# The low parts of two probability tiles per image, subtracted by GpSimd in place of VectorE

## The diff under test

The subtraction that makes `probs_low` leaves VectorE's `split_parts` and stands in GpSimd's list, one before and one after the `f_parts` of the next image. The inverse norm of the image before follows the first of them, and `parts_f` runs one image later in the list than it did. TensorE's `attend` waits for the low part by a semaphore of its own.

```diff
+            def low_part(b, t):
+                n = SPLIT.index(t)
+                pool.wait_ge(high_ready, split_count(b, t))
+                nc.gpsimd.tensor_tensor(probs_low[n][:, :], probs[t][:, :], probs_high[n][:, :].bitcast(F32),
+                                        ALU.subtract).then_inc(low_ready, 1)
...
             for b in range(B):
-                if b == 0:
-                    parts_f(1)
-                if b + 2 < B:
-                    parts_f(b + 2)
-
...
+                low_part(b, SPLIT[0])
+                if b > 0:
+                    invert_norm(b - 1)
+                if b < L:
+                    parts_f(b + 1)
+                low_part(b, SPLIT[1])
+            invert_norm(L)
...
                 nc.vector.tensor_scalar(v_high[n][:, :], values[par][:, t, :], rinv[:, t:t + 1], None,
                                         ALU.mult).then_inc(vh_ready, 1)
-                dve.wait_ge(high_ready, split_count(b, t))
-                nc.vector.tensor_tensor(probs_low[n][:, :], probs[t][:, :], probs_high[n][:, :].bitcast(F32),
-                                        ALU.subtract).then_inc(low_ready, 1)
                 dve.wait_ge(vh_ready, split_count(b, t))
...
             def attend(b, t, after=None, halves_apart=False):
                 if t in SPLIT:
                     pe.wait_ge(vl_ready, split_count(b, t))
+                    pe.wait_ge(low_ready, split_count(b, t))
```

More of the change, by code:

```diff
@@ L267, in parts_f, with invert_norm @@
                                             fg_neg[0:KP, halves[h]].bitcast(F32), ALU.add).then_inc(f_ready, 1)
[L270 to L274, removed]
-                if b == 0:
-                    parts_f(1)
-                if b + 2 < B:
-                    parts_f(b + 2)
+            def low_part(b, t):
[3 more added lines that the diff above has]
+                                        ALU.subtract).then_inc(low_ready, 1)
+            def invert_norm(b):
                 if b < L:
@@ L290, in _ @@
                                         ALU.pow).then_inc(rnorm_ready, 1)
+            pool.wait_ge(neg_ready, H)
+            pool.wait_ge(zeros_set, 4)
+            nc.gpsimd.tensor_tensor(f_parts[0][0:KP, halves[1]], fg32[0:KP, halves[1]],
+                                    fg_neg[0:KP, halves[1]].bitcast(F32), ALU.add).then_inc(f_ready, 1)
+            for b in range(B):
+                low_part(b, SPLIT[0])
[5 more added lines that the diff above has]
+            invert_norm(L)
             pool.wait_ge(table_in, 1)
```

## The program it belongs to

```python
xf = x.reshape(B, Cc, N)                      # 8, 128, 1024
x_f = einsum('oc,bcn->bon', Wf, xf) + bf      # 16 rows
x_g = einsum('oc,bcn->bon', Wg, xf) + bg
x_h = einsum('oc,bcn->bon', Wh, xf) + bh      # 128 rows
beta = softmax(einsum('bci,bcj->bij', x_f, x_g), axis=-1)
x = x + gamma[0] * einsum('bci,bij->bcj', x_h, beta)
...
x_n = x_flat / maximum(norm(x_flat, axis=2), 1e-12)
cos = einsum('bcn,bdn->cd', x_n, x_n) / B
_, idx = top_k(-abs(cos).T, 4)                # each channel's partners
...                                           # mean, variance and scaling over them
```

## The kernel as it stood

| | |
|---|---|
| timed runs, median of 3 (lowest to highest) | 214.68 us (214.36 to 214.85) |
| profiled execution, span from first to last instruction | 211.9 us |
| TensorE (PE) busy | 186.4 us, 88% |
| VectorE (DVE) busy | 173.7 us, 82% |
| ScalarE (ACT) busy | 143.9 us, 68% |
| GpSimd (POOL) busy | 34.3 us, 16% |
| PE share of the chain that ended last | 71% |
| DVE share of that chain | 13% |

### One profiled run, no edit

One profiled execution on the slowest core, in us unless ns is written; L12 is line 12 of the kernel. 1 busy time (PEld: TensorE's weight loads), 2 busy tenths in 40 slices (PEclk: granted clock), 3 DMA queues, 4 the chain that ended last, 5 costly groups with the idle time before them and its releaser, 6 DMA issues.

```text
span 211.9 us, 2596 instructions
## 1 busy us (share of the span) xinstructions
PE 186.4 (88%) x727; PEld 115.2 (54%) x727; DVE 173.7 (82%) x317; ACT 143.9 (68%) x256; POOL 34.3 (16%) x39
## 2 busy tenths in 40 slices
PE   7669979999999999999999999999999999983100
PEld 3435546465765676466756675657465756462000
DVE  6588989979898889979797979887988898766660
ACT  2548976799379955995499658984799378740320
POOL 0200210034003400160007100520034001001400
PEclk9999999999999999999999999999999999997555
DMA  6240002500060007000520052002200020000198
GB/s 207 89 162 0 0 0 100 203 0 0 39 257 3 0 0 292 6 0 3 205 94 0 0 186 111 0 0 99 99 0 0 3 99 0 0 0 0 53 403 336
DMA packets 4904, 16.16 MB, mean 76 GB/s; under 512 B 544, under 2 KB 672, under 8 KB 4896
## 3 DMA queue, kind: packets, MB, share of 16 engines
q1 hardware_dynamic: 4320, 14.68, 18.4%
q10 hardware_dynamic: 576, 1.38, 1.7%
HBM read 4.52 MB, written 4.19 MB: 41 GB/s over the span
## 4 chain that ended last, share of the span: by engine, by line
PE 71%; DVE 13%; ACT 6%; issue 5%; POOL 1%; DVEq 0%; ACTq 0%; POOLq 0%
PE o_ps L636 40%; PE s_ps L617 11%; PE w_ps L611 6%; PE w_ps L606 6%; DVE nmax L404 3%; PE w_ps L651 3%; ACT probs L318 3%; PE w_ps L645 2%; PE o_ps L603 2%; DVE y_all L596 1%; DVE probs_low L418 1%; DVE g_parts L427 1%; DVE y_cur L447 1%; ACT probs_high L324 1%; DVE values L435 1%
## 5 line engine op out<-in xcount | busy, mean ns | idle before, releaser
L318 ACT ACTIVATE probs<-s_ps,nmax 128x1024 f32<-128x1024 f32 x64 | 70.9, 1108 | 40.5 <-DVE nmax L404 40.5
L636 PE MATMUL o_ps<-probs,vnorm 128*128 128x512 f32 x192 | 90.2, 594 | 0.5 <-DVE y_cur L447 0.5
L404 DVE TENSOR_REDUCE nmax<-s_ps 128x1 f32<-128x1024 f32 x64 | 77.9, 1218 | 10.2 <-PE s_ps L617 9.8
L617 PE MATMUL s_ps<-g_parts,f_parts 128*128 128x512 f32 x128 | 51.6, 485 | 4.6 <-ACT probs L318 2.3
L636 PEld LDWEIGHTS o_ps<-probs,vnorm 128*128 128x128 f32 x192 | 35.3, 189 | 28.8 <-issue 23.2
L266 POOL TENSOR_TENSOR f_parts<-fg,fg_neg 64x512 fp32r<-64x512 f32 x14 | 24.0, 1713 | 122.1 <-ACT fg_neg L311 122.1
L617 PEld LDWEIGHTS s_ps<-g_parts,f_parts 128*128 128x128 f32 x128 | 21.2, 190 | 20.7 <-issue 14.0
L418 DVE TENSOR_TENSOR probs_low<-probs,probs_high 128x1024 fp32r<-128x1024 f32 x16 | 19.5, 1221 | 1.3 <-ACT probs_high L324 1.2
L427 DVE TENSOR_TENSOR g_parts<-fg,fg_neg 64x512 fp32r<-64x512 f32 x16 | 13.9, 871 | 6.6 <-ACT fg_neg L311 6.5
L335 ACT ACTIVATE vnorm<-values,rinv 128x128 f32<-128x128 f32 x48 | 18.8, 391 | 0.0
L611 PEld LDWEIGHTS w_ps<-wd,x_cur 128*128 128x128 f32 x112 | 14.7, 192 | 6.7 <-issue 6.7
(11 more groups left out here) (90 smaller groups left out, 165.7 us busy)
## 6 DMA issues: line engine op xcount, KB each, us to landing
x_all<-x_dram SPq DMA_DIRECT2D x7, 512.0 KB, 4.0
x_cur<-x_all SPq DMA_DIRECT2D x7, 512.0 KB, 3.2
y_all<-y_cur SPq DMA_DIRECT2D x7, 512.0 KB, 2.9
out_dram<-y_all SPq DMA_DIRECT2D x5, 512.0 KB, 5.8
out_dram<-y_all ACTq DMA_DIRECT2D x2, 512.0 KB, 4.1
x_all<-x_dram SPq DMA_DIRECT2D x2, 256.0 KB, 3.7
out_dram<-y_all SPq DMA_DIRECT2D x2, 256.0 KB, 2.2
wd<-wide_dram ACTq DMA_DIRECT2D x1, 256.0 KB, 4.3
```

What stands on the lines that cost most here:

```text
L318: nc.scalar.activation(probs[t][:, :], s_ps[t % 2][:, :], ACT.Exp, bias=nmax[:, t:t + 1], accum_out=rsum[:, t:t + 1]).then_inc(exp_done, 1)
L404: nc.vector.reduce_max(nmax[:, t:t + 1], s_ps[t % 2][:, :], AX_X, negate=True).then_inc(max_ready, 1)
L617: last = nc.tensor.matmul(s_ps[t % 2][:, h], f_parts[par][:, t * P:(t + 1) * P], g_parts[par][:, h], start=True, stop=True)
L636: last = nc.tensor.matmul(o_ps[:, halves[h]], weights[:, :], rows[:, halves[h]], start=(t == 0 and n == 0), stop=(t == T - 1 and n == len( ...
```

## On the chip

Slower: a run takes 0.99% more time than it did.

The changed kernel takes 216.78 us as the median of 4 runs (216.51 to 216.87); the kernel before, in the same comparison, 214.52 us (214.27 to 214.85). The ratio is 1.0099, with a 95% interval of 1.0085 to 1.0114: 2.26 us, or 1.0%, slower. The span of the profiled execution grew by more, from 211.9 to 215.0 us.

A forecast was written before the change was run, and what follows sets the result against it. The prediction took TensorE to bound the steady part. It summed 214.7 + 3.5 + 1.3 - 1.0 to about 218.4 us and said 218.0 us, since part of the waits may be hidden; range 214.2 to 220.5 us.

The forecast's parts named there:

- TensorE bounds the steady part: Steady images: TensorE busy for all 22.30 us, VectorE for 19.48 us, so taking work from VectorE gives nothing there by itself.
- GpSimd needs about 2.5 us: Each moved subtraction: estimated 2.5 us on GpSimd, from 1.29 us for a 64x512 addition, against 1.22 us on VectorE.
- the two engines exclude each other: VectorE's addition with two SBUF inputs took 1.59 us beside GpSimd's, ending 0.54 us after it: they seem to exclude each other.
- `v_low`, with two SBUF inputs, is what waits: Tile 3, steady image: v_low ready at about 86.3, GpSimd holding until 88.4; it and the row maxima wait 2.1 us.
- VectorE's load grows by 1.8 us net per image: Per image: 4.2 us of new waits against 2.44 us saved on VectorE, 1.8 us net.
- idle time absorbs 1.3 us: End of an image: VectorE's idle of 0.88 and 0.42 us absorbs 1.3 us of the added load.
- 0.5 us reaches TensorE in seven images, 3.5 us: Late residual: 0.5 us per image reaches TensorE, about 3.5 us over seven images.
- the first image wins about 1 us: First image, where TensorE still waits: the subtraction is on the chain, v_low slips in ahead of GpSimd, about 1 us gained.
- the last image loses 1.3 us: Last image: the subtraction at 184.18, on the chain that ended last, takes 2.5 in place of 1.22 us, costing 1.3 us.

## Looking back

### Why the prediction was right in its direction, and where its terms missed

The main cause of the slowdown is that VectorE's small operations wait for GpSimd's long one. `v_high` takes 0.29 us by itself and up to 2.47 us beside GpSimd's subtraction of 2.36 us. Below, this is called the block. With that subtraction held back until VectorE had made `v_high` and `v_low`, all else left as changed, the kernel took 214.45 us in place of 216.78 us, and the six images between the first and the last residual fell from 135.25 us back to 133.28 us. A second cost, about 1 us, is that the last image waits for the slower subtraction itself.

- That TensorE bounds the steady part, so that nothing is won there: right. With GpSimd held back, VectorE was busy 11.1 us less over these six images than before the change, and they took 133.28 us against 133.29.
- That GpSimd needs about 2.5 us, worked out from its 64x512 addition: near, 2.36 us in the median, 1.94 times VectorE's 1.22 us. The Trainium skill, in "GPSIMD Engine Reference", section "Elementwise — side-by-side cycle accounting", gives a ratio of 1.96 for a two-input addition of 2048 columns; this trace agrees.
- That the two engines exclude each other: right. In the kernel with a GpSimd subtraction that nobody reads, VectorE's subtraction took 2.92 us in place of 1.22. The Trainium skill, in "SBUF — State Buffer", section "SBUF: two separate sides", calls the shared port pair an exclusive lock, which the operation that starts first holds for its whole length; the traces agree that the wait lasts to the end, as `v_high` ends 0.09 us after GpSimd. Which of the two was first they don't settle: the recorded starts are 0.01 us apart, with `v_high`'s the earlier.
- That `v_low`, with two SBUF inputs, is what waits, with `v_high` in front of it passed over: this step missed. Ten times it was `v_high`, with one SBUF tile and a scalar per row; `v_low` waited twice, and four tiles went free. The wait was of the forecast size, 2.0 to 2.2 us against 2.1, and the row maxima behind it were late either way.
- That VectorE's load grows by 1.8 us net per image, that idle time absorbs 1.3 us and that 0.5 us reaches TensorE in seven images, 3.5 us: the mechanism was right, the size too large. VectorE's busy time, blocked time included, grew by 1.82 us per image, but 1.49 us was absorbed and 0.33 us came through. It did so over six images: 1.96 us. That the growth met the forecast's 1.8 us is in part luck: the waits of `v_high` and `v_low` less the subtractions saved come to 1.4 us per image. Most of the rest is a term that the forecast left out: the delayed `g_parts` additions now fell into GpSimd's `f_parts` and took 0.85 us in the mean in place of 0.69, two of them per image. The first block came only at tile 7 of the second image; before that, VectorE had begun `v_low` each time before GpSimd started.
- That the first image wins about 1 us, since `v_low` slips in ahead of GpSimd: the size was right, 0.98 us, and `v_low` did slip in, but not all of the gain need be the subtraction's. VectorE's two `g_parts` additions there took 0.69 us each in place of 1.59 and 1.69 us, because GpSimd's `f_parts` now started behind them. How much each gave isn't shown.
- That the last image loses 1.3 us, through tile 7 alone: too small, 2.03 us. Tile 7's longer subtraction was near: with it alone put back on VectorE the kernel took 215.72 us, 1.06 us less. Tile 3 was left out of the sum; it cost 1.07 us, read from the residual to the end of tile 7's high part (14.41 us before, 15.48 us after). That is the block again: `v_high` took 2.47 us there and stands on the chain that ended last. With GpSimd held back the last image was still 1.59 us longer than before, as TensorE waited 1.00 us for tile 7's low part and 0.46 us for tile 3's; the added wait had put off tile 3's by 0.9 us.

The forecast terms, +3.5, +1.3 and -1.0 us, make 3.8 us, and with 214.7 us 218.5 us, not 218.4. The terms as measured, -0.98, +1.96, +2.03 and +0.09 us for the tail, make 3.1 us of span. The two misses, 1.5 us too much in the steady images and 0.7 us too little in the last, partly cancelled, which is luck. The timed difference is smaller still, 2.26 us. The changed kernel's profiled execution took 216.78 us over a span of 215.0 us, 1.8 us outside it; an execution of the kernel before with 214.5 us had a span of 212.1 us, 2.4 us outside. Where these 0.6 us outside the span went is open, and so is why other executions of the kernel before had spans up to 0.7 us longer than the profiled 211.9 us.

### What to carry to other kernels

Moving an SBUF-to-SBUF operation to an idle GpSimd doesn't only take its time off VectorE: while it runs, VectorE's own SBUF operations can stand still, and an operation of 0.29 us took up to 2.47 us. So place a long GpSimd operation where VectorE's next operations read PSUM, here by one wait that lets two small ones pass first; this wait, which only delays GpSimd, was worth 2.3 us, and brought the kernel back to the time before the change, not below it. And where another engine bounds the steady part, as TensorE does here, even a transfer without these waits won only in the fill (about 1 us), and lost it again where the pipeline drains: the last subtraction alone, put back on VectorE, gave 1.06 us.

### What the runs showed of the hardware that was not expected

- `v_high`, a TENSOR_SCALAR with one SBUF tile of 128x128 float32 as input, was blocked by GpSimd like the operations with two SBUF inputs (2.25 to 2.47 us in place of 0.29). The Trainium skill, in the section on SBUF's two sides named above, counts VectorE's two-port modes among what takes the shared pair; no run here shows which mode `v_high` ran in. The rows leave room for it: from 512 to 1024 columns a TENSOR_SCALAR of the closing group norm, all in SBUF, goes from 547 to 808 ns, and a two-input addition or subtraction from 0.69 to 1.22 us. By estimate from these that is 0.51 against 1.04 ns per column, half the time; that `v_high` runs in such a mode is not shown.
- VectorE's operations that read PSUM were not held up under GpSimd's subtraction: the row maximum took 1.22 us at 21.29 in the changed kernel, and `half_cos`, with a second input in SBUF, 0.35 us at 85.97 in the one with GpSimd held back.
- In the kernel with the GpSimd subtraction that nobody reads, the subtraction of a tile from itself, float32 to float32, took 1.89 us; that of two different tiles into FP32R took 2.36 us. Which of the two differences makes it wasn't tried.
- The block works the other way round as well: in that kernel GpSimd's `nsq`, one element per partition and 0.2 to 0.3 us elsewhere, took 1.19 us beside VectorE's blocked subtraction.
